# When a TensorE program loads the tile numbers of its message stage

**Profiler page.** How to read it: one execution, slowest core, us unless ns; L and a number is a source line. 1 busy time by engine, 2 the same in 40 slices (tenths; PEclk the granted TensorE clock), 3 DMA queues, 4 the chain that set the end, 5 groups by cost and what they waited for, 6 DMA issues and landing times. The chain is left out here.

```text
span 2211.7 us, 35009 instructions
## 1 busy us (share of the span) xinstructions
PE 1475.5 (67%) x9210; PEld 1268.7 (57%) x9211; DVE 1726.6 (78%) x4167; ACT 811.9 (37%) x2282; POOL 1299.2 (59%) x1232
## 2 busy tenths in 40 slices
PE   0596755666656564576676666772799988888860
PEld 0353545656555563266665566661598888886760
DVE  8998347777777876588887888877479999997678
ACT  0696421111111111433333333331366677663320
POOL 0588547777777773177777777760067777770000
PEclk9998778776877875778888887776589999998555
DMA  4000223333333333233333333343111211226213
GB/s 95 1 2 2 44 87 101 100 98 100 100 98 100 99 100 41 74 99 102 100 101 101 99 99 101 99 84 108 35 29 36 45 36 36 45 36 169 58 43 109
DMA packets 71194, 166.59 MB, mean 75 GB/s; under 512 B 24865, under 2 KB 34067, under 8 KB 70782
## 3 DMA queue, kind: packets, MB, share of 16 engines
q0 software_dynamic: 52560, 112.66, 20.5%
q1 hardware_dynamic: 17702, 48.89, 7.9%
q10 hardware_dynamic: 770, 3.20, 0.4%
HBM read 138.15 MB, written 26.39 MB: 74 GB/s over the span
## 5 line engine op out<-in xcount | busy, mean ns | idle before, releaser
L439 POOL DMA_INDIRECT region_k<-kv_tab,idx x832 | 851.7, 1024 | 368.7 <-issue 214.8
L747 PE MATMUL PS<-ident,region_x 128*125 128x128 bf16 x848 | 112.9, 268 | 397.8 <-DVE region_x L1236 397.7
L455 POOL DMA_INDIRECT region_c<-gate_tab,idx x280 | 290.0, 1036 | 85.3 <-issue 70.1
L747 PEld LDWEIGHTS PS<-ident,region_x 128*125 128x125 bf16 x848 | 82.0, 165 | 447.3 <-DVE region_x L1236 446.8
L781 PE MATMUL PS<-region_c,region_v 125*128 x1680 | 316.9, 349 | 0.5 <-ACT region_v L554 0.5
L756 PE MATMUL PS<-region_v,region_x 128*125 128x136 f32 x1664 | 314.5, 349 | 0.0
L1281 DVE TENSOR_TENSOR region_a<-PS,region_k 128x512 f32<-128x512 f32 x208 | 143.6, 690 | 217.4 <-DMA region_k<-kv_tab,idx 134.1
L756 PEld LDWEIGHTS PS<-region_v,region_x 128*125 128x125 f32 x1664 | 296.4, 257 | 0.0
L563 ACT ACTIVATE region_v<-att 128x32 f32<-128x32 f32 x208 | 47.7, 229 | 643.4 <-DVE att L1289 643.4
L781 PEld LDWEIGHTS PS<-region_c,region_v 125*128 125x128 f32 x1680 | 280.2, 251 | 0.8 <-issue 0.8
L1254 DVE TENSOR_TENSOR region_x<-PS,region_x 125x136 f32 x832 | 242.2, 291 | 20.5 <-PE PS L756 7.6
(11 more groups left out here) (247 smaller groups left out, 2480.9 us busy)
## 6 DMA issues: line engine op xcount, KB each, us to landing
region_k<-kv_tab,idx POOLq DMA_INDIRECT x832
expert_tab<-region_k SPq DMA_DIRECT2D x25, 448.0 KB
region_a<-expert_tab SPq DMA_DIRECT2D x13, 448.0 KB
kv_tab<-region_b SPq DMA_DIRECT2D x10, 560.0 KB
region_c<-gate_tab,idx POOLq DMA_INDIRECT x280, 2.5
region_x<-in_x SPq DMA_DIRECT2D x1, 2800.0 KB
x_tab<-region_x SPq DMA_DIRECT2D x5, 560.0 KB
region_x<-x_tab SPq DMA_DIRECT2D x1, 2800.0 KB
```

The source lines that it names most:

```text
L439: nc.gpsimd.indirect_dma_start(out=kv[:, g % RB1, j, :], out_offset=None, in_=kv_tab, in_offset=bass.IndirectOffsetOnAxis(ap=idx[0][:, g * ...
L455: nc.gpsimd.indirect_dma_start(out=GAT[:, c, :], out_offset=None, in_=gate_tab, in_offset=bass.IndirectOffsetOnAxis(ap=idx[1][:, c:c + 1], ...
L747: last = nc.tensor.transpose(bank16(par)[0:S_.shape[2], j * 128:(j + 1) * 128], S_[:, j, :], ident16[:, :])
```

**Timings so far.**

| | us |
|---|---|
| median of three runs | 2212.41 (2212.24 to 2214.39) |
| the profiled execution, its own time | 2213.55 |
| span of the profiled execution | 2211.7 |
| message stage, first look-up to last sum | 2032.64 to 2148.53 |
| TensorE busy from 2065 to 2085 | 16.36 of 20 |
| VectorE busy from 2065 to 2085 | 12.54 of 20 |
| granted TensorE clock from 2065 to 2085 | 0.50 of full speed |

**Task.**

```python
a_src = (h * att_src).sum(-1)
a_dst = (h * att_dst).sum(-1)
e = jax.nn.leaky_relu(a_src[src] + a_dst[dst], negative_slope=0.2)
e_max = jax.ops.segment_max(e, dst, num_segments=M)
ee = jnp.exp(e - e_max[dst])
denom = jax.ops.segment_sum(ee, dst, num_segments=M)
alpha = ee / (denom[dst] + 1e-16)
msg = h[src] * alpha[:, :, None]
agg = jax.ops.segment_sum(msg, dst, num_segments=M)
```

**Patch.** In each round the tile numbers for the look-ups are loaded one round ahead, behind the transposes of the same chunk, and those for the sums are loaded a second time directly ahead of the sums, instead of being kept in registers since the look-up.

```diff
             pe.wait_ge(GS["adm"], 1)
-            at = {0: tiles_of(0)}
-            look_up(0, at[0])
+            look_up(0, tiles_of(0))
             transposed_S2(2)
-            at[1] = tiles_of(1)
-            look_up(1, at[1])
+            look_up(1, tiles_of(1))
+            looked = tiles_of(2)
             for c in range(NC):
                 if c + 2 < NC:
-                    at[c + 2] = tiles_of(c + 2)
-                    look_up(c + 2, at[c + 2])
+                    look_up(c + 2, looked)
                 if c + 3 < NC:
                     transposed_S2(c + 3)
-                add_messages(c, at.pop(c))
+                    looked = tiles_of(c + 3)
+                add_messages(c, tiles_of(c))
```

**Predicted.** Three loops of nearly one length were taken to bound the stage, TensorE's sequencer reaching 6.8 us a round after the change. Rounds 1.5, start 0.7 and tail 2.0 us were summed as 4 us more: 2216.0 us, range 2211.0 to 2222.0.

**Outcome.** About level: a run takes 0.29% more time than it did.

The changed kernel takes 2218.41 us (median of 8 runs, 2217.43 to 2221.79) against 2212.32 us for the kernel before (8 runs, 2206.74 to 2216.91, three of them those of the table ahead). The ratio is 1.0029, 95% interval 1.0018 to 1.0041: slower by 0.3%, or 6.1 us. The profiled execution has a span of 2216.0 us, 4.3 us more than that of the kernel before.

The account below looks back on a forecast made before the run.

Parts of the forecast that it names:

- 1.5 in the rounds: Message stage's rounds: each stays or grows by 0.1 us, 1.5 us over some 15 rounds.
- The 1.16 us ahead of the look-ups can be hidden: TensorE's round: the change empties this gap, winning at most about 0.2 us a round.
- VectorE's loop of mask, messages and sums: Message stage: mask and messages ready 4.33 us after the sums, then sixteen sums in 2.17, making 6.5 us.
- A load can run behind the transposes: TensorE's round: look-ups with sixteen loads ahead of them had followed the transposes without a gap, so loads there can hide.
- The gap moves in front of the sums: TensorE's round: sequencer needs 6.8 us in all, sums take 2.17, and the round stays or grows by 0.1 us.
- Each round grows by 0.5 us: Strongest way to clearly slower: unhidden transpose issue, costlier loads; 2.7 us at the ends, 2222.5 us; no chance of its own.
- The tail loads 40 numbers anew: Last three groups: 2.9 us of repeated loads, partly hidden by a 0.86 us wait, costing 2.0 us.
- The first sums start 0.7 us later: Start of the message stage: the first sums begin about 0.7 us later.

**Why the prediction was right, and where a term was small.**

The forecast was a little slower: about 4 us more, 2216.0 us, in a range of 2211 to 2222. It came to 2218.4 us, slower by 0.3%. Of its two main outcomes the one held likelier, within 0.2% (0.52), did not come; slower by over 0.2% (0.43) did. The terms of its sum come to 4.2 us (1.5 in the rounds, 0.7 at the start, 2.0 at the tail), while 2216.0 is 3.6 above the time before.

The main cause of the slowdown is the second load of each unit's tile number. TensorE's sequencer does the loads in turn with its look-ups, transposes and sums, and there was room for eight more numbers a chunk, but not for sixteen. In the trace of the changed kernel two loads of 1.10 us stand between transposes and sums, and the second ends at 2066.9, after VectorE's messages that the sums had waited for (2066.78). Two measurements show that this costs. With half of the second load taken out the round fell from 6.80 to 6.69 us, against 6.67 before, and the kernel took as long as before (ratio 0.9998, 0.9982 to 1.0015; its stage, in the one trace, was still 2.0 us longer than before, nearly all of it at the two ends). With a third load put in, each round grew by the whole of it, 1.19 us, to 8.00 us, and the kernel by 1.1% against before.

Point by point:

- *The 1.16 us ahead of the look-ups can be hidden, but it buys at most 0.2 us a round, since VectorE's loop of mask, messages and sums is nearly as long.* Right, and even that was too hopeful. In the kernel with only half of the second load, where the gap is empty and the sequencer is ready in time, the round is 6.69 us and the chain runs through VectorE from one group of sums to the next. The loop had been put at 6.5 us; 0.13 us from VectorE's last message to the first sum, which it left out, and sums of up to 2.27 us where 2.17 was taken make most of the rest.
- *A load can run behind the transposes.* Right: the look-ups follow the sums without a gap in the changed kernel. The Trainium skill, page "Advanced Engine Details and Errata", section "Sequencer Loop", says that engine instructions are pushed into a queue, while a control instruction starts executing in the sequencer's microcode (ucode), and that other engine instructions can be queued meanwhile. If a load is such a control instruction, it can be free only as long as the queue in front of it lasts. This trace agrees: 1.87 us of transposes cover most of two loads of 1.10 us, and 0.64 us of idle TensorE is left ahead of the sums, which need the loaded numbers and started at 2067.08, behind the end of the second load (2066.9).
- *The gap moves in front of the sums, which then go at the pace at which they are issued, and a round grows by 0 to 0.1 us.* Right in kind: 0.64 us idle there, and sums of 2.14 to 2.24 us where 2.17 was forecast. Not all of the 0.64 is the price of the second load: with half of that load TensorE still stood idle for 0.43 to 0.59 us there, waiting for VectorE's messages, and a round of the changed kernel is only 0.14 us longer than before. That is a little over the forecast; that eleven rounds come to 1.50 us, the very sum forecast for some fifteen at 0.1, is partly luck. That the number of loads counts and not their place is shown by the kernel that has the second load but leaves the first where it was: 6.86 us a round, with the old gap ahead of the look-ups and the sums queued behind the transposes.
- *Each round grows by 0.5 us, to 2222.5 us in all, only if the issue of the transposes isn't hidden and a load costs more than the gap shows.* This did not come: the first load of a round begins 0.1 us after the transposes do (2064.7 against 2064.58), and against a gap of 1.16 us a load lasts 1.10 and costs 1.19 when one more is put into a full round. What took the time above the forecast are the two ends, 4.19 us against the 2.7 of the forecast.
- *The tail loads 40 numbers anew, 2.0 us.* Near: 1.89 us from the start of the fourteenth sums on, or 1.30 from their end. With the numbers of the last two chunks kept, 1.79 us came back.
- *The first sums start 0.7 us later.* This term was too small, and it is the main one that was: from the first look-up to the third group of sums the changed kernel needs 2.30 us more. Of these, 0.36 lie ahead of the third chunk's transposes, where TensorE's program is as before (see below). Counted from those transposes, the first sums start 0.90 us later (9.32 against 8.42 us), the second group another 1.15 us (6.86 against 5.71 us from first to second), and the third wins 0.11 back. Before, the first sums had stood queued behind the transposes and ran in 0.98 us; unqueued they take 2.16 us, and VectorE's next mask waits for their end. The forecast gave the issued pace to the sums of the rounds, where it costs little, and not to the first, where it costs most of the difference.

The 0.36 us go with the granted clock, not with the loads. While the second chunk was transposed the clock was 1.00 of full speed in the kernel before, and two groups of eight transposes took 0.61 and 0.64 us; in the changed kernel it was 0.54 on average, sixteen took 1.86 us, and ScalarE, which copies them, stood idle for 0.28 us. The kernel with half of the second load had 0.98 there and lost 0.01 us; the other three changed kernels had 0.50, 0.57 and 0.80 and lost 0.39, 0.38 and 0.25 us.

A little later the clock differs too: between 2044.9 and 2048.6 us it was 0.64 of full speed in the kernel before and 0.50 after, that is, the kernel before spent part of this stretch at the upper of the two levels. That is not why the first sums took 0.98 us there: in their first 0.50 us, still at 0.50, ten of the sixteen had begun, against four in the first 0.50 us of the changed kernel. The look-ups behind them took 2.08 us at 1.00 and 2.10 at 0.50. The clock was at 0.50 in both through the rounds from 2055.5 on. Why it rose in the one trace and not in the other wasn't tested.

**What to carry to other kernels.**

Before hiding a wait of an engine, add up everything that its sequencer does in one round, register loads and address arithmetic too, and compare it with the loops of the other engines: here two loops of 6.7 us stood side by side, so emptying one engine's gap won nothing, the first sixteen more numbers to load cost 0.14 us a round, and the next sixteen 1.19. Values that a program already holds in registers are worth keeping if they fit; where they don't, keep half. Look at the first and the last round by themselves, because there is nothing there to hide a load behind: 4.2 of the 5.7 us arose outside the eleven steady rounds.

**What the runs showed of the hardware.**

A load of tile numbers into registers took 1.10 us with sixteen, 0.59 with eight and 0.34 with four, the last in the tail of the kernel that loads half a second time; that is 0.064 us a number and some 0.08 for the load (an estimate from these three). Put into a full round, sixteen cost 1.19 us. A pair of weight load and matmul whose address comes from a register went out every 0.134 to 0.14 us when nothing was queued (16 sums in 2.14 to 2.24 us at a granted clock of 0.50), and 16 look-ups, addressed in the same way, took 2.08 us at 1.00. Behind a queue of transposes the same sums took 1.42 to 1.76 us (in the chain), and 0.98 us in the one group whose messages had lain ready for 1.66 us.
